# First mix ahead of the modulation's rows, tiles normalised step by step, scatters spread over steps, scores in front of state outputs

**Profile.** How to read it: one execution, slowest core, us unless ns; L and a number is a source line. 1 busy time by engine, 2 the same in 40 slices (tenths; PEclk the granted TensorE clock), 3 DMA queues, 4 the chain that set the end, 5 groups by cost and what they waited for, 6 DMA issues and landing times. The chain is left out here.

```text
span 636.2 us, 10071 instructions
## 1 busy us (share of the span) xinstructions
PE 561.0 (88%) x3360; PEld 474.8 (75%) x3360; DVE 386.2 (61%) x1086; ACT 261.2 (41%) x609; POOL 285.8 (45%) x337
## 2 busy tenths in 40 slices
PE   2997886555999999999999999749999999999996
PEld 2476774524888878888888888638888888888885
DVE  3826688851344756887887887423375686575532
ACT  1363422003667655454454544223543433323331
POOL 2202216671004667889888663303343434343422
PEclk9988995575999999999999999868999999999998
DMA  8969501133576641320220220010200200010110
GB/s 253 251 183 313 199 1 67 66 108 113 160 205 197 205 131 45 84 59 26 83 63 12 57 56 2 1 25 18 33 18 9 35 12 1 1 34 1 34 35 33
DMA packets 81234, 51.39 MB, mean 81 GB/s; under 512 B 52384, under 2 KB 77216, under 8 KB 81056
## 3 DMA queue, kind: packets, MB, share of 16 engines
q1 hardware_dynamic: 76496, 41.59, 24.3%
q0 software_dynamic: 3072, 8.39, 4.3%
q10 hardware_dynamic: 1616, 0.78, 0.5%
HBM read 32.12 MB, written 18.61 MB: 80 GB/s over the span
## 5 line engine op out<-in xcount | busy, mean ns | idle before, releaser
L1316 POOL TENSOR_TENSOR mlp_h_lo<-mlp_hid,mlp_h_hi 128x512 fp32r<-128x512 f32 (+1 forms) x48 | 63.8, 1329 | 129.1 <-ACT mlp_h_hi L1483 129.1
L1632 POOL DMA_INDIRECT ret_y<-slot_out,slot x32 | 33.1, 1033 | 59.8 <-DMA slot_out<-front_yout 52.0
L1483 ACT CAST mlp_h_hi<-mlp_hid 128x512 fp32r<-128x512 f32 (+1 forms) x48 | 29.8, 620 | 45.7 <-DVE mlp_hid L1389 25.4
L1391 DVE SCALAR_TENSOR_TENSOR mlp_hid<-bank,mlp_s_in,mlp_sil 128x512 f32<-128x512 f32 (+1 forms) x24 | 18.1, 752 | 42.4 <-ACT mlp_sil L1475 42.4
L1099 PE MATMUL bank<-w_exp,front_e_f 128*128 x188 | 42.0, 348 | 0.1
L769 DVE TENSOR_TENSOR front_e_hid<-front_e_silu,bank 128x96 f32<-128x96 f32 x47 | 11.9, 253 | 49.6 <-ACT front_e_silu L890 49.2
L1389 DVE TENSOR_TENSOR mlp_hid<-mlp_sil,bank 128x512 f32<-128x512 f32 (+1 forms) x24 | 16.5, 687 | 40.2 <-ACT mlp_sil L1475 40.2
L109 PE MATMUL bank<-mlp_f_hi,w_mlp_hi 128*128 128x512 f32 x88 | 36.3, 412 | 2.8 <-DVE mlp_f_lo L1365 2.8
L109 PE MATMUL bank<-w_qkvg_hi,ret_f_hi 128*128 128x512 f32 x96 | 38.2, 398 | 0.0
L109 PE MATMUL bank<-w_qkvg_hi,ret_f_lo 128*128 128x512 f32 x96 | 37.5, 390 | 0.0
L109 PE MATMUL bank<-w_qkvg_lo,ret_f_hi 128*128 128x512 f32 x96 | 37.4, 390 | 0.0
(11 more groups left out here) (280 smaller groups left out, 1712.8 us busy)
## 6 DMA issues: line engine op xcount, KB each, us to landing
slot_in<-front_zeros SPq DMA_DIRECT2D x1, 6016.0 KB, 20.8
front_xin<-slot_in SPq DMA_DIRECT2D x47, 128.0 KB, 2.3
slot_out<-front_yout SPq DMA_DIRECT2D x47, 128.0 KB, 2.3
ret_rope<-in_rope SPq DMA_DIRECT2D x8, 512.0 KB
x<-in_x SPq DMA_DIRECT2D x8, 256.0 KB, 8.1
out<-x SPq DMA_DIRECT2D x8, 256.0 KB, 2.3
w_exp<-in_w_gate SPq DMA_DIRECT2D x8, 192.0 KB, 4.3
w_exp<-in_w_up SPq DMA_DIRECT2D x8, 192.0 KB, 4.4
```

The costliest lines, as they stand in the source:

```text
L1316: nc.gpsimd.tensor_tensor(m["h"][1][part, j, :], m["hid"][g % 2][part, :], f32(m["h"][0][part, j, :]), ALU.subtract).then_inc(h_lo.sem, 1)
L1391: nc.vector.scalar_tensor_tensor(hid, up, m["s_in"][part, 1, j:j + 1], sil, ALU.mult, ALU.mult).then_inc(prod.sem, 1)
L1483: nc.scalar.copy(m["h"][0][hidden(j), j, :], m["hid"][g % 2][hidden(j), :]).then_inc(h_hi.sem, 1)
L1632: nc.gpsimd.indirect_dma_start(y_of(t)[:, k, b, :], None, slot_out[0:passed.pages_by(t) * P, :], bass.IndirectOffsetOnAxis(ap=keep["slot"] ...
```

**Old kernel.**

- median of 3 runs: 637.5 us (632.28 to 638.29)
- profiled execution: 637.92 us
- its span in the trace: 636.2 us
- TensorE busy, share of the span: 561.0 us, 88%
- VectorE busy: 386.2 us, 61%
- ScalarE busy: 261.2 us, 41%
- GpSimd busy: 285.8 us, 45%
- mean granted TensorE clock of the span: 0.924
- first product on a gathered expert tile: at 149.6 us

**Task.**

```python
def L0_attn(x, ...):                        # layer 0, token mixing
    x_cat = jnp.roll(x, -T // 2, axis=1)
    x_shift = (x_cat @ W_shift.T) * g + x * (1.0 - g)      # the "mix"
    x_norm = layernorm(x_shift) * ln_gamma + ln_beta
    k, v = x_norm @ W_key.T, x_norm @ W_value.T
    wkv = jnp.exp(-u * sigmoid(k)) * v
    states = scan(state * w + wkv)           # along the tokens
    return states @ W_output.T

def L0_ffn(x, ...):                         # 16 experts, 2 of them per token
    probs = softmax(x @ router_w)
    weights, idx = top_k(probs, 2)
    ...                                     # each token through its 2 experts

mod = (silu(L0_c) @ L0_wmod).reshape(2, 6, 1, -1)
sa, ca, ga, sb, cb, gb = ...                # ga, gb: sign kept, size at least 0.25
h = layernorm(x) * (1 + ca) + sa
x = x + ga * L0_attn(h)
h = layernorm(x) * (1 + cb) + sb
x = x + gb * L0_ffn(h)
...                                         # layer 1: retention, gated MLP, dequantised MLP
```

**Modification.** In `opening`:

- TensorE turns pair 0, mixes tile 0, and then does the rows of the modulation in two halves, at the ends of steps 1 and 2. The repeats of the gates and shifts move to step 3. The turning of the pairs goes to the end of steps 1 and 2. The router's scores go ahead of the state outputs and the turning of h goes to the end of the step.
- VectorE normalises each pair of tiles behind its moments, spread over steps 0 to 2, and finishes the rows at the end of step 2.
- GpSimd issues the scatters by a count per step, some of them ahead of the roots.
- `choose` compares both indices in one instruction, from the integer index, and `new_pages` rounds up to 128 by adding and subtracting a large number.
- ScalarE follows the new order.

```diff
--- before.py
+++ after.py
@@ -294,6 +294,8 @@
     G = len(GROUPS)
     LAST = [t + n - 1 for t, n in GROUPS]
     CHOOSE, PLACE = 5, 6
+    ROUND_TO_P = float(3 * 2 ** 22 * P)
+    AHEAD_OF_ROOTS, BEHIND_ROOTS = {8: 2, 10: 3}, {8: 4, 9: 2, 10: 5}
     END = J + 5
     w0 = lay0["w0"]
     AHEAD, BACK = 6, 4
@@ -331,7 +333,6 @@
     spares = iter(range(64))
     m.slots(["best"], [GT, 8], 2)
     m.slots(["index"], [GT, 8], 2, U32)
-    m.slots(["place"], [GT, 2], 2)
     m.slots(["lead", "lead_th"], [GT], 2)
     m.slots(["member", "position", "later", "earlier", "within"], [GT, E], 2)
     m.slots(["picked"], [2 * GT, E], 2)
@@ -344,7 +345,7 @@
     for name in ("ends", "passed"):
         m.add(name, [G, E])
     m.slots(["limit", "offset"], [E], 2)
-    m.add("pages", [E], I32)
+    m.add("pages", [E])
     for name in ("grown", "reach", "ahead", "further", "worth"):
         m.add(name, [E])
     m.add("numbers", [2])
@@ -400,6 +401,7 @@
     def LG(g): return of_group(bank[7], g)
     PS, CNT, TAB = bank[0][:, 0:E], bank[0][:, E:2 * E], bank[7][0:2, 384:384 + P]
     def over_tiles(ap, n=GT): return ap.unsqueeze(1).to_broadcast([P, n, E])
+    def both_chosen(g): return lay0["chosen"][:, :, GROUPS[g][0] * B:GROUPS[g][0] * B + wide(g), :]
     def chosen(k, g): return lay0["chosen"][:, k, GROUPS[g][0] * B:GROUPS[g][0] * B + wide(g), :]
     feat_of = m["feat"][:].rearrange("p c b (h t) n -> p c b h t n", h=2)
     def x_tile(t, b, h): return keep["x"][:, b, t + h * H2, :]
@@ -476,16 +478,17 @@
             step(nc.gpsimd.tensor_tensor(m[name + "_ve"][s][:], variances(m[name + "_mv"][s]), keep["ln_eps"][:].to_broadcast([P, n]), ALU.add))
             nc.gpsimd.tensor_tensor(m[name + "_rstd"][s][:], m[name + "_ve"][s][:], keep["neg_half"][:, 0:n], ALU.pow).then_inc(gone.sem, 1)
 
-        def scattered_at(t): return LAST[group(t)] + PLACE + 1 + t - GROUPS[group(t)][0]
-
-        def scatter(t):
-            pool.wait_ge(slots_out.sem, slots_out.now(group(t)))
-            if t == 0:
-                pool.wait_ge(zeroed, 16)
-            for b in range(B):
-                for k in range(2):
-                    nc.gpsimd.indirect_dma_start(slot_in, bass.IndirectOffsetOnAxis(ap=keep["slot"][:, k, t, b:b + 1], axis=0),
-                                                 m["h"][:, t, b, :], None).then_inc(scattered, 16)
+        rows_left = [(t, b, k) for t in range(J) for b in range(B) for k in range(2)]
+
+        def scatter(n):
+            for _ in range(n):
+                t, b, k = rows_left.pop(0)
+                if b == 0 and k == 0 and t == GROUPS[group(t)][0]:
+                    pool.wait_ge(slots_out.sem, slots_out.now(group(t)))
+                    if t == 0:
+                        pool.wait_ge(zeroed, 16)
+                nc.gpsimd.indirect_dma_start(slot_in, bass.IndirectOffsetOnAxis(ap=keep["slot"][:, k, t, b:b + 1], axis=0),
+                                             m["h"][:, t, b, :], None).then_inc(scattered, 16)
         nc.gpsimd.memset(keep["neg_half"][:], -0.5)
         nc.gpsimd.memset(keep["ln_eps"][:], LN_EPS)
         nc.gpsimd.memset(keep["rms_eps"][:], RMS_EPS * D)
@@ -502,18 +505,18 @@
         pool.wait_ge(ready, 3)
         nc.gpsimd.affine_select(out=m["before"][:], in_=m["ones"][:], pattern=[[1, P]], compare_op=ALU.is_ge, fill=0.0,
                                 base=-1, channel_multiplier=-1).then_inc(ready, 1)
-        for t in range(H2):
+        for t in range(H2 - 1):
             rsqrt(t, "x", x_var, x_rstd)
         for k in range(END + 1):
+            scatter(AHEAD_OF_ROOTS.get(k, 0))
             if 0 <= k - 1 < J:
                 rsqrt(k - 1, "mix", mix_var, mix_rstd)
+            if k == 1:
+                rsqrt(H2 - 1, "x", x_var, x_rstd)
             if 0 <= k - 3 < J:
                 rsqrt(k - 3, "res", res_var, res_rstd)
-            for t in range(J):
-                if scattered_at(t) == k:
-                    scatter(t)
-        for t in (t for t in range(J) if scattered_at(t) > END):
-            scatter(t)
+            scatter(BEHIND_ROOTS.get(k, 0))
+        scatter(len(rows_left))
 
     def vector(v, between):
         step = Steps(v, Signal(v_steps, 0))
@@ -649,7 +652,7 @@
 
         def choose(g):
             s, n = g % 2, wide(g)
-            best, index, place = (m[x][s][:, 0:n] for x in ("best", "index", "place"))
+            best, index = (m[x][s][:, 0:n] for x in ("best", "index"))
             member, earlier = m["member"][s][:, 0:n], m["earlier"][s][:, 0:n]
             v.wait_ge(logits.sem, logits.now(LAST[g]))
             scores = LG(g)
@@ -662,10 +665,8 @@
                 last = nc.vector.max_index(index[:, i, :], best[:, i, :], scores[:, i, :])
             step(last)
             v.sem_inc(scores_in.sem, 1)
-            step(nc.vector.tensor_copy(place, index[:, :, 0:2]))
-            for k in range(2):
-                last = nc.vector.tensor_tensor(chosen(k, g), over_tiles(m["iota"][:], n), place[:, :, k:k + 1].to_broadcast([P, n, E]), ALU.is_equal)
-            step(last)
+            step(nc.vector.tensor_tensor(both_chosen(g), m["iota"][:].unsqueeze(1).unsqueeze(1).to_broadcast([P, 2, n, E]),
+                                         index[:, :, 0:2].rearrange("p n k -> p k n").unsqueeze(3).to_broadcast([P, 2, n, E]), ALU.is_equal))
             step(nc.vector.tensor_tensor(member, chosen(0, g), chosen(1, g), ALU.add))
             step(nc.vector.tensor_reduce(m["group_sum"][s][:], member.rearrange("p n e -> p e n"), AX.X, ALU.add))
             if g:
@@ -679,11 +680,10 @@
             s = g % 2
             limit, offset = m["limit"], m["offset"]
             v.wait_ge(counts.sem, counts.now(g))
-            step(nc.vector.tensor_scalar(m["pages"][:], CNT, float(P - 1), None, ALU.add))
-            step(nc.vector.tensor_scalar(m["pages"][:], m["pages"][:], -P, None, ALU.bitwise_and))
-            step(nc.vector.tensor_copy(limit[1 - s][:], m["pages"][:]))
-            nc.vector.tensor_tensor(m["reach"][:], limit[1 - s][:], offset[s][:], ALU.add)
-            step(nc.vector.tensor_tensor(m["grown"][:], limit[1 - s][:], limit[s][:], ALU.subtract))
+            step(nc.vector.tensor_scalar(m["pages"][:], CNT, (P - 1) / 2, ROUND_TO_P, ALU.add, ALU.add))
+            nc.vector.tensor_scalar(limit[1 - s][:], m["pages"][:], ROUND_TO_P, None, ALU.subtract)
+            nc.vector.scalar_tensor_tensor(m["reach"][:], m["pages"][:], ROUND_TO_P, offset[s][:], ALU.subtract, ALU.add)
+            step(nc.vector.scalar_tensor_tensor(m["grown"][:], m["pages"][:], ROUND_TO_P, limit[s][:], ALU.subtract, ALU.subtract))
             step(nc.vector.tensor_tensor_scan(m["ends"][:, g, :], m["ones"][:, 0:E], m["grown"][:],
                                               m["ends"][:, g - 1, E - 1:E] if g else 0.0, ALU.mult, ALU.add))
             step(nc.vector.tensor_tensor(m["ahead"][:], m["ends"][:, g, :], m["reach"][:], ALU.subtract))
@@ -729,16 +729,11 @@
         silu_of_c()
         moments_of_x(0)
         columns(0)
+        normalized(0)
         moments_of_x(1)
-        normalized(0)
         input_weights()
         normalized(1)
         moments_of_x(2)
-        moments_of_x(3)
-        normalized(2)
-        normalized(3)
-        finish_rows(0)
-        constants()
         for k in range(END + 1):
             if 0 <= k - 3 < J:
                 scan(k - 3)
@@ -746,7 +741,9 @@
                 modulated(k - 4)
             if 0 <= k - 1 < J:
                 moments_of_mixed(k - 1)
-            if k == 2:
+            if k == 1:
+                normalized(2)
+            if k == 3:
                 output_weights()
             if 0 <= k - 3 < J:
                 add_attention(k - 3)
@@ -756,6 +753,12 @@
                 shift(k - 1, "mix", mix_rstd, mix_shift)
             if 0 <= k - 2 < J:
                 weighted_value(k - 2)
+            if k == 1:
+                moments_of_x(3)
+            if k == 2:
+                normalized(3)
+                finish_rows(0)
+                constants()
             if k - PLACE in LAST:
                 place(LAST.index(k - PLACE))
             if k - CHOOSE in LAST:
@@ -785,8 +788,8 @@
             between(v, k)
 
     def scalar(act, between):
-        def copy_rows(l):
-            for n in range(2):
+        def copy_rows(l, numbers=(0, 1)):
+            for n in numbers:
                 act.wait_ge(rows_done, 2 * l + n + 1)
                 nc.scalar.copy(flat(m["rows"][l][0:B, 2 * n:2 * n + 2, :]), rows_bank(l, n)[0:B, :]).then_inc(rows_copied, 1)
 
@@ -856,23 +859,26 @@
         nc.scalar.activation(m["u_exp"][:], m["u_bc"][:], ACT.Exp).then_inc(exps, 1)
         nc.scalar.activation(lay0["decay"][:], m["dec_raw"][:], ACT.Exp).then_inc(exps, 1)
         for k in range(END + 1):
-            if 0 <= k < H2:
-                features(k)
             if k == 0:
-                copy_rows(0)
-            if k == 2:
+                features(0)
+            if k == 3:
```

(45 more changed lines are left out.)

**Outcome.** Change in run time: +0.41%.

The changed kernel takes 638.85 us (median of 17 runs, 636.06 to 640.37), the kernel before 637.07 us (median of 17, 632.05 to 638.73). The ratio is 1.0041, 95% interval 1.0022 to 1.0060: slower by 0.4%, small but clear of noise. The forecast was 632.5 us and its range ended at 638.5.

A forecast was written before the change was run, and what follows sets the result against it. The time was taken to follow when the last scatter leaves GpSimd, within the first 150 us. From 637.5 us, less 1 (opening), 2 (VectorE arithmetic) and 2 (scatters), scores even: 632.5 us, range 626 to 638.5.

The forecast's parts named there:

- the opening's term: TensorE's opening, first mix ahead of the modulation's rows: perhaps 5 us idle won, less a new wait of some 4, 1 us gained.
- The way to the other side: Strongest case against: router costs 0.9 to 1.7 us in each of five steps, gates' wait its full 4 us, giving 641 us.
- VectorE arithmetic: Choice and page count on VectorE: about 0.6 us less a group, three groups ahead of the deciding slots, 2 us gained.
- scatters: GpSimd: no backlog remains, so the end is group three's slots (123.9) plus sixteen scatters (20.3), 144.2; 2 us gained.
- Scores ahead of the state outputs: Choice gets scores sooner, but router's products lie inside the loop between transposed weighted values, where TensorE waits 9.7 us; called even.

**Why the prediction was wrong.**

**The main cause.** The change is slower because TensorE now waits for the finished rows of the modulation at the head of step 3. The change itself made this wait, by moving the second half of the rows to just before the step that needs them and putting the gates' repeats in front of the next mix. It is 4.56 us of standing still, and 5.5 to 5.8 us in the time: with the gates' repeats behind the mix, and everything else as changed, the kernel took 632.54 us, against 638.85 (by the ratios to the kernel before 0.9955 against 1.0041, which is 5.5 us; by the medians, each against the kernel before as measured beside it, 4.0 us under and 1.8 us over, which is 5.8). With the opening of the change alone it took 640.75 us, against 636.58 for the kernel before on the same chip. The Trainium skill, "Trainium Architecture — The Big Picture", section "What this means for kernel authors", says that engines run in parallel and one blocks another only through a semaphore between them; this is such a case: the last input of the work behind the repeats, ScalarE's normalised tile, was there at 34.5 us, and that work, a turning and a mix, started at 42.0 and 42.9.

**The step that failed is the opening's term.** It was put as idle time to be won, perhaps 5 us, less a new wait of some 4 us, so 1 us gained. The wait was sized rightly (4.56 us). The 5 us to be won were not there; the forecast had named no wait that would go. Up to the second turned weighted value TensorE's waits add up to 9.1 us before; in the changed kernel they are 9.3 us without the new wait and 13.9 with it. What the early first mix won in waits ahead of the first weighted value (5.6 against 7.0 us) was lost again behind the new wait (3.7 against 2.1 us). So the whole wait stayed in the time, and the opening alone cost 4.2 us (4.8 by the ratio) in place of gaining 1. The first weighted value was turned 7.6 us sooner, but the gates' and shifts' repeats, 4.0 us, had only been put off behind it.

Behind the wait, step 3 had become the longest step (22.1 us from the first turned weighted value to the second, against 9.7 before): gates, shifts, a mix, the last turned pair, and then the state output, which needs ScalarE's features of that pair and started at 51.89 us. VectorE's key argument stands behind the adding of that output, and so TensorE idled another 2.90 us before 55.50. The forecast took TensorE's work as the limit of this stretch and did not follow the order of one step through the other two engines.

The clock makes the way out worth more than the wait. In the changed kernel the eight gate matmuls took 3.78 us and the next mix 4.3 us, where they took 1.99 and 2.8 us when the wait was gone. Windows of the changed kernel (stretch, length, busy time and instructions of each engine, then TensorE's granted clock, DMA share, GB/s):

```profile
...
30.00:40.00 10.00, 5.44 (x25) 3.25 (x24) 6.82 (x26) 3.74 (x9) 0.89 (x2) 0.79 0.54 118
...
40.00:50.00 10.00, 10.00 (x37) 7.17 (x37) 1.72 (x8) 3.50 (x7) 1.13 (x2) 0.70 0.90 289
...
```

The 4.26 us from 42.94 to 47.20 are one mix that runs mostly at the lower of the two levels, 1.2 GHz; with no wait ahead of it the same mix went at 2.4 GHz. The Trainium skill says in "TensorE: Matmul & The Clock Gate", section "What's actually happening", that the throttled clock is the default and that activity releases it. The order in this trace (idle, then half clock) agrees, with 3.78 against 1.99 us; but the kernel before had a granted clock of 0.83 over 30 to 40 us with TensorE busy for 9.51 of them, so idle time is not the whole of it. The clock does not explain the lag against the kernel before, which had its own low stretches: from 12 us to the second weighted value TensorE was busy 30.2 us before and 30.1 us after. It was 28.1 us with the gates behind the mix.

**The way to the other side named the right wait.** It charged the gates' wait in full and the scores' price in each of five steps, and came to 641 us. That sum is 632.5 + 4 + 5 times 0.9; at the upper price of 1.7 us for the scores it would be 645. Its half on the gates was what happened, and it should have been the likeliest case. The measured 638.85 us lies below it, since the scores cost some 0.8 us in all and not 0.9 in each of five steps.

**That the gates behind the mix took 632.54 us, just the forecast, is luck.** Without the wait the opening gained 1.6 us at the second weighted value, where 1 had been counted with the wait in it, and the other parts differ too.

**VectorE arithmetic 2 us, scatters 2 us: right in kind.** The two together, on an otherwise unchanged kernel, brought 2.8 us (633.74 against 636.58) where 4 had been counted; the interval, 0.7 to 4.3 us, holds both. The trace of that execution has 1.7 and 1.8 us. The comparison that stands in for the cast and the two comparisons takes 0.29 us, and the backlog of scatters went as forecast: in the changed kernel GpSimd now stands idle before the third group's slots (1.14 us), sends sixteen scatters at 1.27 us, and the last starts 19.6 us behind the slots, against 21.2 before.

**Scores ahead of the state outputs, called even, cost some 0.8 us.** With the scores put back behind the outputs, the changed kernel took 637.70 us. In steps 5 and 6, which are bound by the loop from one turned weighted value to the next, the router's products inside the loop lengthened the step by 0.5 us (9.87 and 8.21 us against 9.37 and 7.69). The products take 0.96 us at full clock there; about half of that was covered. VectorE shows the same thing as a wait for the state output; all its waits for that in the first 150 us, in the changed kernel (0.2 us before, 3.7 with the scores put back):

```profile
...
DVE x L632 <- PE bank L1012: 6.1, 4, 3.5
...
```

Of these 6.1 us the longest, 3.54 us, is the one of step 3 above. The size of 0.8 us rests on two ratios with overlapping intervals (1.0041 and 1.0029); the trace, counted from the second weighted value to the last scatter, has 1.0 us. So its sign is shown by steps 5 and 6 and by VectorE's waits, though step 7 went the other way (8.87 us in the changed kernel against 9.66, with the clock at 1.00 against 0.83 there), and its size is not well known.

**The sum by parts.** Opening +4.8, arithmetic and scatters -2.5, order of the scores about +0.8 gives +3.1 us by the ratios, where the change measured +2.6; by the medians it is +4.2, -2.8 and +0.7, so +2.1, where the change measured +1.8. The intervals of the parts (some 0.3% or 2 us each way) cover the difference.

**What to carry to other kernels.**

Work that is moved to just before its consumer brings the consumer's whole chain with it: count the copy and the finishing on the other engines (here 0.56 and 3.2 us), and put independent work of the same engine, here the mix, between producer and consumer. Take a step's length from the last wait in it and not from an engine's sum of work, and before idle time is counted as won, name the waits in the trace that will go: here they added up to 9.1 us before and still to 9.3 after, without the new one. Look at the clock behind a new wait of some microseconds, since taking this one out saved some 2.4 us of busy time beside 4.1 us of idle time. A bundle of changes hides its parts: here two parts gained 2.8 us and the position of one call lost 5.5 to 5.8.

**What the runs showed of the hardware.**

TensorE's wait of 4.56 us was followed by about 3.8 us for eight matmuls that otherwise took 1.99 us, in two kernels alike (3.78 and 3.77 us). I had expected the wait and not its echo. Even so the clock isn't the wait's alone: with the wait gone, the granted clock from 40 to 50 us was 0.67, and the keys and values there (L994) took 1.75 us against 1.06 at full clock, so the low stretch had moved to later, shorter work. And the kernel before had 0.83 from 30 to 40 us with 0.5 us of idle time; what brings the clock down there is open. First the two lines of the kernel with the gates behind the mix, then that of the kernel before:

```profile
...
40.00:50.00 10.00, 6.89 (x30) 4.07 (x29) 3.91 (x18) 6.10 (x14) 1.81 (x4) 0.67 0.89 297
...
43.16 1.75 PE L994 MATMUL bank<-w,front_mfeat 128*128 128x128 f32 x8
...
```

```profile
...
30.00:40.00 10.00, 9.51 (x44) 6.92 (x42) 2.25 (x13) 5.00 (x11) 2.02 (x4) 0.83 0.53 114
...
```

The granted clock of a window is no proof of full speed at the start of an execution: it reads 1.00 from 10 to 20 us in the changed kernel, while the first part of the first mix took 2.07 us there (at 18.09) for what takes 1.03 us in the next mix.
